# The front of an adaLN block on eight cores: loads reordered, the value weight scaled in pieces with a late shift, norm passes on GpSimd, the gate bias on TensorE

## The chip, the cores and the metric

The kernel runs on one Trainium2 chip, on all 8 NeuronCores with the same program; each core has one batch element of 2048 tokens by 1024 features. The metric is the device time in microseconds of the slowest core. TensorE multiplies matrices into PSUM, VectorE and ScalarE do elementwise work and empty PSUM, GpSimd does elementwise work from SBUF and issues the loads that cast float32 to bfloat16, and SyncE issues the plain loads and stores.

## What is computed

```python
mod = (_silu(L0_c) @ L0_wmod).reshape(L0_c.shape[0], 6, 1, -1)
sa, ca, ga, sb, cb, gb = (mod[:, 0], mod[:, 1], mod[:, 2], mod[:, 3], mod[:, 4], mod[:, 5])
ga = (2 * (ga >= 0) - 1) * jnp.maximum(jnp.abs(ga), 0.25)   # gb in the same way
h = _layernorm(x, axis=-1) * (1 + ca) + sa
x = x + ga * _L0_attn_ref(h, w_qkv, proj, w_out, b_out)
h = _layernorm(x, axis=-1) * (1 + cb) + sb
x = x + gb * _L0_ffn_ref(h, gamma_x, gamma_slot, slot_embeds, w1, w2)
```

The attention has 8 heads of 128 and a window of 7 tokens. Queries and keys go through `proj` to 64 features and `elu(.) + 1`; the scores of the window weigh the values, are divided by their sum, and the result goes through `w_out` and gets `b_out`. The second part (a soft mixture of slots with two large matrices) is the longer one and is not touched by the change.

## The kernel before

The program has two blocks. The block "front" computes everything up to the normed input of the second part, and the block "moe" the rest; the blocks are separated, so nothing of "moe" starts before the last engine has left "front". Each engine runs its own list of instructions in the order in which it is written; semaphores, counted up by instructions and loads, are all that ties the lists together. NT = 16 tiles of 128 tokens, NA = 17 windows of 122 queries, NS = 21 steps, DJ = 8 feature chunks.

The front has four stages. In the first, GpSimd's queue issues the casting loads in order: the projection, the halves of the scale `ca_w` (2 MiB each in float32), those of the shift `sa_w`, four pieces of the value weight (1 MiB each), then the key and query weights. SyncE loads x tiles 0 to 2, the small constants and then the other tiles into four buffers `xr`. TensorE turns scale and shift into columns (`col_mod`, line 480), multiplies the shift by the value weight (line 629), and VectorE then scales the weight in place by 1 + ca (line 810).

The second stage is the value loop, 17 turns (lines 635 and 813). In turn i TensorE computes `values(i)`, 2 halves of 8 products of 512 columns (line 508), transposes tile i+2 (`turn_n`, line 497), and in later turns folds the query/key weights with `proj` (`fold`, `bias`). VectorE evicts both halves with the shift's row added (line 816), then runs `norm1(i+3)` (line 698), `stats(i+4)` (line 686), `aggr(i+4)`, and scales folded weights. ScalarE computes the root of each tile's variance (`root1`, lines 910 and 913) and evicts the transposes. `norm1` writes the normed tile that `turn_n` reads, and its end (`n_ok`) lets SyncE load the tile four further on.

The third stage has eight units of queries and keys for the first 512 tokens: eight products (line 542), an exponential on ScalarE (936), a clamp on GpSimd (430), and a combination on VectorE (716). Two row products `ga` give the gate. The fourth is a pipeline of 21 steps (lines 656, 841, 974 and 452). Step s has two more units (s below 12), one row product of the second modulation (`cs`, s below 4, whose weights pass one after the other through the one buffer `cs_w`, loaded by GpSimd at line 470), the scores of window s (566), masked by VectorE (754), sums (578) and weighted values (589) of window s-1, whose reciprocals ScalarE computes (`z_log` 945, `z_inv` 951) and with which VectorE evicts (`out_evict`, 768), and the output projection of tile s-3 in two halves (604), which VectorE adds to x (`project_evict`, 782). GpSimd has added the gated bias to x before (`add_gab`, 437). Tile t1 = s-4 gets its second norm: mean (845), x minus mean times scale (854), square sum on ScalarE (980), root (994, 997), shift and root in one pass on VectorE (867) giving h, its square sum on ScalarE (1005). Tile t2 = s-5 gets the root of that (984, 990), is scaled by GpSimd (`to_xn`, 447), transposed (613) and evicted (1013).

All query/key units, gate and modulation rows and projections share three PSUM banks in turn, in the order of `_g_order`; `g_mm` counts their products and `g_ev` their evictions.

## Time and profile before

| | us |
|---|---|
| median of three runs (1883.42 to 1908.62) | 1883.71 |
| the profiled execution | 1884.74 |
| its span on the slowest core (cores: 1874.2 to 1883.2) | 1883.2 |
| first value product | 66.11 |
| first query/key product of the first 512 tokens | 139.88 |
| last instruction of the front | 363.65 |

Engines over the whole span: TensorE 92% busy, VectorE 59%, ScalarE 35%, GpSimd 23%. In a list of groups each line gives the line of the kernel, the engine, the operation, the tile written and those read, the shapes, the count, the busy time, the mean duration, and how long the engine was idle just before, with who ended that idle time. In a timeline each line begins with the start and the duration in us, and a bracket at its end holds the idle time before it and its releaser. The granted clock is a share of 2.4 GHz: 1.00 is 2.4 GHz, 0.50 is 1.2 GHz. Ends of matmuls are modelled, so the pace of a run of them is read from their starts.

### The profile page before, as it was taken

How to read it: one execution, taken by the hardware profiler on the slowest of the kernel's cores; microseconds unless marked ns; L12 is line 12 of the kernel's file. 1: busy time of each engine (PE TensorE's matmuls, PEld its weight loads, DVE VectorE, ACT ScalarE, POOL GpSimd, SP SyncE). 2: the span in 40 equal slices, each digit the busy share in tenths (PEclk: the TensorE clock that was granted, in tenths of full speed). 3: DMA queues.
4: the chain of work that ended last, by engine and by line, in shares of the span. 5: the costliest groups of instructions: out<-in, count | busy, mean ns of one | idle time of the engine just before them, and what ended most of it. 6: DMA issues, size and time to landing. Idle time of an engine off the chain costs nothing.

```text
span 1883.2 us, 25302 instructions; the slowest of 8 cores (1874.2 to 1883.2 us)
## 1 busy us (share of the span) xinstructions
PE 1726.4 (92%) x8805; PEld 813.5 (43%) x8978; DVE 1106.4 (59%) x1282; ACT 660.7 (35%) x1051; POOL 441.9 (23%) x270
## 2 busy tenths in 40 slices
PE   1697887589999999999999999999999999999997
PEld 1353343234444444444444444444444444444443
DVE  1474687476666766564446443634273435599992
ACT  1242477554334434313531253025401550232230
POOL 2003455200000000000364035503470338000000
PEclk9998899789999999999999999999999999999998
DMA  9965325599999999563464446353554447697821
GB/s 170 219 147 83 85 103 149 143 247 263 249 253 258 267 244 257 207 220 122 147 219 166 164 163 220 144 170 144 209 193 151 157 171 250 182 291 238 252 90 45
DMA packets 92827, 350.72 MB, mean 186 GB/s; under 512 B 7200, under 2 KB 48544, under 8 KB 75296
## 3 DMA queue, kind: packets, MB, share of 16 engines
q1 hardware_dynamic: 73552, 265.18, 42.2%
q0 software_dynamic: 19152, 83.91, 21.1%
q8 instruction: 76, 1.25, 0.3%
q14 instruction: 47, 0.39, 0.1%
HBM read 300.85 MB, written 94.37 MB: 210 GB/s over the span
## 4 chain that ended last, share of the span: by engine, by line
PE 67%; DMA 4%; POOL 4%; DVE 2%; issue 2%; ACT 1%; DVEq 0%; SPq 0%; ACTq 0%; POOLq 0%
PE bank L1434 20%; PE bank L1525 16%; PE bank L1568 11%; PE bank L1425 9%; PE bank L1400 8%; DMA rm_rep<-slot_embeds 4%; POOL reg_h L1304 4%; PE bank L1412 1%; DVE z_sl L1794 1%; ACT reg_h L1939 1%; DVE reg_a L1666 0%; DVE m_run L1651 0%; DVEq L1656 0%; POOL reg_a L1290 0%; PE bank L1544 0%
## 5 line engine op out<-in xcount | busy, mean ns | idle before, releaser
L1400 PE MATMUL bank<-xn_fm,reg_h 128*128 128x512 bf16 x1004 | 230.0, 385 | 12.4 <-ACT reg_h L1939 8.8
L1425 PE MATMUL bank<-reg_a,xn_tm 128*128 128x512 bf16 x994 | 222.4, 379 | 2.1 <-DVE reg_s L1676 0.5
L1434 PE MATMUL bank<-xn_fm,reg_f 128*128 128x512 bf16 x880 | 198.7, 379 | 1.8 <-DVE reg_s L1676 1.0
L1400 PEld LDWEIGHTS bank<-xn_fm,reg_h 128*128 128x128 bf16 x1024 | 101.4, 99 | 135.2 <-issue 18.8
L1973 ACT ACTIVATE reg_h<-m_run 128x512 bf16<-128x512 f32 x128 | 80.1, 626 | 204.2 <-DVE m_run L1722 136.3
L1425 PEld LDWEIGHTS bank<-reg_a,xn_tm 128*128 128x128 bf16 x1024 | 98.9, 98 | 115.0 <-issue 1.5
L1644 DVE TENSOR_REDUCE nmx<-reg_h 128x1 f32<-128x2048 f32 x32 | 73.1, 2286 | 121.0 <-ACT reg_h L1939 121.0
L1434 PEld LDWEIGHTS bank<-xn_fm,reg_f 128*128 128x128 bf16 x896 | 87.5, 98 | 107.0 <-issue 1.8
L1290 POOL TENSOR_TENSOR reg_a<-xn_tm 128x2048 bf16<-128x2048 bf16 x16 | 65.1, 4069 | 279.6 <-ACT xn_tm L1973 279.6
L1733 DVE TENSOR_TENSOR m_run<-m_run,bank 128x512 f32<-128x512 f32 x64 | 44.0, 688 | 137.8 <-PE bank L1434 137.8
L1525 PE MATMUL bank<-reg_f,reg_h 128*128 128x512 bf16 x502 | 111.6, 379 | 2.4 <-POOL reg_h L1304 1.9
L1939 ACT ACTIVATE reg_h<-bank,rscale_all 128x512 f32<-128x512 f32 x128 | 82.1, 684 | 77.5 <-PE bank L1400 74.6
L1434 PE MATMUL bank<-xn_fm,reg_s 128*128 128x512 bf16 x442 | 102.3, 379 | 0.3
L1434 PE MATMUL bank<-xn_fm,reg_a 128*128 128x512 bf16 x436 | 101.6, 379 | 0.6
L1946 ACT ACTIVATE reg_e<-reg_h,nmx 128x2048 bf16<-128x2048 f32 x32 | 64.1, 2003 | 84.5 <-DVE nmx L1644 84.5
L1272 POOL DMA_DIRECT2D reg_f<-w x32 | 17.1, 543 | 312.0 <-DMA w_s<-reg_f 162.7
L1525 PEld LDWEIGHTS bank<-reg_f,reg_h 128*128 128x128 bf16 x512 | 50.0, 98 | 62.8 <-issue 2.8
L508 PE MATMUL fb<-wvo,xn_fm 128*128 128x512 bf16 x261 | 62.8, 389 | 13.6 <-DVE wvo L810 13.0
L1727 DVE TENSOR_TENSOR m_run<-m_run,bank 128x512 f32<-128x512 f32 x64 | 44.0, 688 | 52.9 <-ACT m_run L1965 52.9
L1312 POOL TENSOR_TENSOR reg_h<-reg_h 128x2048 bf16<-128x2048 bf16 x16 | 74.1, 4659 | 0.6
L1651 DVE TENSOR_TENSOR m_run<-m_run,reg_h 128x2048 f32<-128x2048 f32 x31 | 70.7, 2282 | 0.0
L1304 POOL TENSOR_TENSOR reg_h<-reg_a,reg_h 128x2048 bf16<-128x2048 bf16 x16 | 67.1, 4223 | 2.1 <-PE bank L1525 2.1
(248 smaller groups left out, 2879.7 us busy)
## 6 DMA issues: line engine op xcount, KB each, us to landing
L_sp<-reg_h SPq DMA_DIRECT2D x32, 1024.0 KB, 16.4
reg_f<-w_s SPq DMA_DIRECT2D x16, 1792.0 KB, 8.1
xr<-x SPq DMA_DIRECT2D x32, 512.0 KB, 5.0
reg_f<-w POOLq DMA_DIRECT2D x32, 512.0 KB, 15.3
reg_f<-w_s SPq DMA_DIRECT2D x8, 2048.0 KB, 9.3
xn_tm<-L_sp SPq DMA_DIRECT2D x16, 1024.0 KB, 14.6
reg_a<-L_sp SPq DMA_DIRECT2D x16, 1024.0 KB, 12.6
rm_rep<-slot_embeds SPq DMA_DIRECT2D x28, 512.0 KB, 18.7
```

The source lines that it names most:

```text
L1290: e.tensor_tensor(hs1[:, a:z], h21[:, a:z], h22[:, a:z], ALU.add).then_inc(mix_ok, 1)
L1304: e.tensor_tensor(h11[:, a:z], hs1[:, a:z], h11[:, a:z], ALU.subtract).then_inc(mix_ok, 1)
L1312: e.tensor_tensor(h12[:, a:z], h12[:, a:z], h11[:, a:z], ALU.subtract).then_inc(mix_ok, 1)
L1400: mm = e.matmul(bank[nb][:, 0:512], se_g[(i // 4) % 2][:, c:c + 128], xn_fm[:, j * N + nb * 512:j * N + (nb + 1) * 512], start=(j == 0), s ...
L1425: mm = e.matmul(bank[6 + n % 2][:, 0:512], xn_tm[:, nt * D + dt * 128:nt * D + (dt + 1) * 128], a_tm[q % 2][:, nt * 512:(nt + 1) * 512], s ...
L1434: mm = e.matmul(bank[bk][:, 0:512], lhs1(u, g_ % 2, pr, kk), rhs1[pr][:, kk * 512:(kk + 1) * 512], start=(first and kk == 0), stop=(kk == ...
L1525: mm = e.matmul(bank[bk][:, 0:512], lhs2[pr][:, c:c + 128], ring[u % 4][:, m * 512:(m + 1) * 512], start=(pr in (1, 2, 7) and m == 0), sto ...
L1568: mm = e.matmul(bank[2 * (i % 3) + half][:, 0:512], w_blk[b % 3][:, s * CB + ti * 128:s * CB + (ti + 1) * 128], proc_at(s, half), start=(s ...
L1644: e.tensor_reduce(nmx[:, i:i + 1], l_sb[i % 2], AX.X, ALU.max, negate=True).then_inc(nm_ok, 1)
L1651: e.tensor_tensor(m_run[:], m_run[:], l_sb[i % 2], ALU.max).then_inc(m_ok, 1)
L1939: e.activation(l_sb[i % 2][:, nb * 512:(nb + 1) * 512], bank[nb][:, 0:512], AF.Copy, scale=rscale_all[:, i:i + 1]).then_inc(l_cp, 1)
L1973: e.activation(dst[:, g_ * 512:(g_ + 1) * 512], src, AF.Gelu).then_inc(ha_ok, 1)
```

## The change

The casting loads are reordered: scale, value weight, shift, projection, key weight. The value weight is loaded into `wv_raw` and scaled piece by piece into `wvs`, and the first value products wait for each piece. The shift's columns are computed in turn 5 of the value loop, its product with the raw weight follows in turn 6 (`value_shift`), the first seven value tiles are evicted without it and GpSimd adds it later (`add_bias`), and the other tiles get it at eviction. The value products join the three rotating banks. `norm1` moves from VectorE to GpSimd. Tiles 0 to 3 are normed and transposed ahead of the loop, and the transposes of turn i are those of tile i+4; folds begin in turn 9 instead of 6. The loads of the gate need no wait any more; the four `cs` rows get buffers of their own, two are computed ahead of the steps and two in step 3. The units of queries and keys are spread as three, three, two and none over steps 0 to 3. In the steps GpSimd no longer adds the gated bias; TensorE does, with a product of the identity and the bias row that opens each projection. In return GpSimd multiplies by the root and adds the shift (`modulate`), which VectorE did in one pass. ScalarE computes both roots of a step in one pair of instructions, and `z_inv` of the first half stands ahead of the square of h. The core of the diff:

```diff
+BVI = 6
+FOLD0 = 9
+QK_AT = {0: [(1, 0), (1, 1), (1, 2)], 1: [(1, 3), (1, 4), (1, 5)], 2: [(1, 6), (1, 7)]}
+for _s in range(4, 12):
+    QK_AT[_s] = [(_s // 4 + 1, 2 * (_s % 4)), (_s // 4 + 1, 2 * (_s % 4) + 1)]
...
@@ -400,75 +427,118 @@
...
             def _(e):
-                e.dma_start(proj_bf[:], dr["proj"][:]).then_inc(proj_in, 16)
                 for h in range(2):
                     e.dma_start(ca_w[:, h * 4096:(h + 1) * 4096], dr["wmod"][1, h]
                                 ).then_inc(ca_in[h], 16)
+                for p in range(4):
...
-                    e.dma_start(sa_w[h][:, 0:4096], dr["wmod"][0, h]).then_inc(sa_in[h], 16)
-                for p in range(4):
-                    e.dma_start(wvo[:, p * 2048:(p + 1) * 2048],
-                                dr["wv"][:, p * 2048:(p + 1) * 2048]).then_inc(wv_in[p], 16)
...
+                def norm1(i):
+                    e.wait_ge(r1_ok, i + 1)
+                    if i >= 2:
+                        e.wait_ge(nt_mm, i - 1)
+                    e.tensor_scalar(n_bf[i % 2][:], xr[i % 4][:], mv[:, 2 * i:2 * i + 1],
+                                    r1[:, i:i + 1], ALU.subtract, ALU.mult).then_inc(n_ok, 1)
+
+                def add_bias(i):
+                    if i == 0:
+                        e.wait_ge(g_ev, G_NO[("bv", 1)] + 1)
+                    e.tensor_tensor(v_at(i, 0, D), v_at(i, 0, D), bv_row[:], ALU.add
...
+                def load_row(k):
+                    e.dma_start(cs_w[k], dr["wmod"][4 - k // 2, k % 2]
+                                .rearrange("p (k n) -> p k n", n=1024)).then_inc(cs_in[k], 16)
...
+                def modulate(s):
+                    t = s - 4
+                    e.wait_ge(rs_okf, s - 3)
+                    e.wait_ge(a_ok, t + 1)
+                    if t == 0:
+                        e.wait_ge(g_ev, G_NO[("cs", 3)] + 1)
+                    if t >= 2:
+                        e.wait_ge(xn_ok, t - 1)
+                        e.wait_ge(sqh_ok, t - 1)
+                    e.tensor_scalar(h_t[t % 2], a_t, rs[:, 2 * s:2 * s + 1], 1.0,
+                                    ALU.mult, ALU.mult).then_inc(ar_ok, 1)
+                    e.wait_ge(ar_ok, t + 1)
+                    e.tensor_tensor(h_t[t % 2], h_t[t % 2], sbr, ALU.add).then_inc(h_ok, 1)
+
+                def to_xn(s):
+                    t = s - 5
+                    e.wait_ge(rs_okf, s - 3)
+                    e.tensor_scalar(v_at(t, 0, D), h_t[t % 2], rs[:, 2 * s + 1:2 * s + 2],
+                                    2.0 ** 20, ALU.mult, ALU.mult).then_inc(xn_ok, 1)
+
...
-                e.dma_start(cs_w, dr["wmod"][4, 0]).then_inc(cs_in, 16)
+                for h in range(2):
+                    e.dma_start(ga_w[h], dr["wmod"][2, h].rearrange("p (k n) -> p k n", n=1024)
+                                ).then_inc(ga_in[h], 16)
+                for i in range(NA):
+                    if i + 4 < NT:
+                        norm1(i + 4)
+                    if i > BVI and i - BVI - 1 <= BVI:
+                        add_bias(i - BVI - 1)
                 e.wait_ge(f_mm, 8)
-                for h in range(2):
-                    e.dma_start(ga_w[h], dr["wmod"][2, h]).then_inc(ga_in[h], 16)
...
+                                ).then_inc(wv_in[p], 16)
+                e.wait_ge(f_mm, 16)
+                load_row(3)
                 for u in range(8):
-                    phi_min(u)
+                    phi_min(0, u)
+                e.wait_ge(g_mm, G_NO[("ga", 0)] + 1)
+                load_row(2)
+                e.wait_ge(gg_ok, 2)
+                e.wait_ge(k_in, 112)
+                e.tensor_tensor(gab[:], b_out, ga_row[:], ALU.mult).then_inc(gab_ok, 1)
                 for s in range(NS):
-                    if s < 12:
-                        phi_min(8 + 2 * s)
+                    units = qk_at(s)
+                    if 0 <= s - 4 < NT:
+                        square_mean(s - 4)
+                    if units:
+                        phi_min(*units[0])
                     if s >= 5:
-                        to_xn(s - 5)
-                    if s < 12:
-                        phi_min(9 + 2 * s)
-                    if s == 0:
-                        e.wait_ge(gg_ok, 2)
-                        e.wait_ge(k_in, 112)
-                        e.tensor_tensor(gab[:], gab[:], bvga[:], ALU.mult).then_inc(gab_ok, 1)
-                    if s in (1, 2):
-                        fold_out(2 * s + 2)
-                        fold_out(2 * s + 3)
-                    if 2 <= s < 2 + NT:
-                        add_gab(s - 2)
+                        to_xn(s)
+                    for b, u in units[1:]:
+                        phi_min(b, u)
+                    if 0 <= s - 4 < NT:
+                        modulate(s)
                     if s < 3:
-                        e.wait_ge(g_mm, G_NO[("cs", s)] + 1)
-                        e.dma_start(cs_w, dr["wmod"][4 if s == 0 else 3, (s + 1) % 2]
-                                    ).then_inc(cs_in, 16)
+                        fold_out(5 + s)
...
                 def project(t, half):
-                    no = G_NO[("p", t, half)]
...
+                        e.wait_ge(wo_okp, 3)
+                        e.wait_ge(gab_ok, 1)
                     if half == 0:
                         e.wait_ge(o_evf, t + 2)
+                    e.matmul(bk[:, 0:512], ident_bf[:], gab[:, half * 512:half * 512 + 512],
+                             start=True, stop=False)
                     for h in range(H):
                         c = ((h % 2) * 4 + h // 2) * 1024 + (t * 128) % 1024
-                        mm = e.matmul(fb[no % 3][:, 0:512], attn[:, c:c + 128],
-                                      wvo[:, h * D + half * 512:h * D + half * 512 + 512],
-                                      start=(h == 0), stop=(h == H - 1))
...
                 def turn_xn(t):
...
                 for i in range(NA):
                     values(i)
-                    if i + 2 < NT:
-                        turn_n(i + 2)
...
+                    if i + 4 < NT:
+                        turn_n(i + 4)
+                    if i == BVI - 1:
+                        col_mod(sa_w, sa_in, fb[6])
+                    if i == BVI:
+                        e.wait_ge(sa_ok, 1)
+                        value_shift(0)
+                        value_shift(1)
+                    if i > FOLD0:
+                        bias(2 * (i - FOLD0) - 2)
+                        bias(2 * (i - FOLD0) - 1)
+                    if i >= FOLD0:
+                        fold(2 * (i - FOLD0))
+                        fold(2 * (i - FOLD0) + 1)
...
@@ -670,6 +750,9 @@
                         denom(s - 1, 1)
                     if 3 <= s < 3 + NT:
                         project(s - 3, 1)
+                    if s == 3:
+                        for k in (2, 3):
+                            row_mod(("cs", k), cs_w[k], cs_in[k], 32)
                     if s >= 5:
...
+                def value_evict(i, half):
+                    no = G_NO[("v", i, half)]
+                    e.wait_ge(g_mm, no + 1)
+                    dst = v_at(i, half * 512, (half + 1) * 512)
+                    if i <= BVI:
+                        e.tensor_copy(dst, fb[no % 3][:, 0:512]).then_inc(g_ev, 1)
+                    else:
+                        e.tensor_tensor(dst, fb[no % 3][:, 0:512],
...
+                    e.wait_ge(wv_in[j // 2], 16)
+                    e.tensor_scalar(wvs[:, j * D:(j + 1) * D], wv_raw[:, j * D:(j + 1) * D],
                                     oneca[:, j:j + 1], None, ALU.mult).then_inc(wv_ok, 1)
...
                 for i in range(NA):
...
                     for half in range(2):
-                        e.wait_ge(v_mm, 2 * i + half + 1)
...
-                                        ).then_inc(v_ev, 1)
-                    if i + 3 < NT:
-                        norm1(i + 3)
+                        value_evict(i, half)
                     if i + 4 < NT:
                         stats(i + 4)
-                        aggr(i + 4)
...
-                        e.scalar_tensor_tensor(nv[:, t1:t1 + 1], m2[:, t1:t1 + 1],
-                                               m2[:, t1:t1 + 1], qx[:, t1:t1 + 1],
-                                               ALU.mult, ALU.subtract).then_inc(nv_ok, 1)
-                    if s < 12:
-                        phi(s // 4 + 1, 2 * (s % 4))
-                    if 0 <= t1 < NT:
-                        e.wait_ge(r2_ok, t1 + 1)
-                        e.wait_ge(a_ok, t1 + 1)
-                        if t1 >= 2:
-                            e.wait_ge(xn_ok, t1 - 1)
-                        e.scalar_tensor_tensor(h_t[t1 % 2], a_t, r2[:, t1:t1 + 1], sbr[:],
-                                               ALU.mult, ALU.add).then_inc(h_ok, 1)
-                    if s < 12:
-                        phi(s // 4 + 1, 2 * (s % 4) + 1)
+                        e.wait_ge(mq_ok, t1 + 1)
+                        e.scalar_tensor_tensor(vq[:, 2 * s:2 * s + 1], qx[:, t1:t1 + 1], 1e-5,
+                                               m2q[:, t1:t1 + 1], ALU.add, ALU.subtract
+                                               ).then_inc(nv_ok, 1)
+                    for b, u in units:
+                        phi(b, u)
                     if s < NA:
                         mask_s(s)
...
+                            e.wait_ge(nv_ok, t1 + 1)
+                        if t2 >= 0:
+                            e.wait_ge(mx_ok, t2 + 1)
+                        a, z = rs_cols(s)
+                        e.activation(lq[:, a:z], vq[:, a:z], AF.Ln).then_inc(lq_ok, 1)
+                        e.wait_ge(lq_ok, s - 3)
+                        e.activation(rs[:, a:z], lq[:, a:z], AF.Exp, scale=-0.5
+                                     ).then_inc(rs_okf, 1)
+                    for b, u in units[1:]:
+                        phi_exp(b, u)
                     if 1 <= s <= NA:
                         z_log(s - 1, 0)
+                        z_inv(s - 1, 0)
                     if 0 <= t1 < NT:
                         e.wait_ge(h_ok, t1 + 1)
                         e.activation(trash[:], h_t[t1 % 2], AF.Square, scale=1.0 / 32,
                                      accum_out=qh[:, t1:t1 + 1]).then_inc(sqh_ok, 1)
                     if 1 <= s <= NA:
-                        z_inv(s - 1, 0)
                         z_log(s - 1, 1)
                         z_inv(s - 1, 1)
                     if t2 >= 0:
```

## Rows read from the trace of the kernel before

**Rows 1.** Stages: us; PE, PEld, DVE, ACT, POOL busy; TensorE clock; DMA share; GB/s
```profile
71.80:139.88 68.08, 66.45 (x550) 36.60 (x560) 51.92 (x100) 27.79 (x54) 1.57 (x3) 1.00 0.76 172
139.88:213.60 73.72, 52.82 (x255) 23.11 (x261) 34.14 (x51) 18.57 (x28) 28.98 (x30) 0.86 0.47 72
213.60:291.30 77.70, 69.09 (x465) 34.01 (x473) 64.45 (x123) 58.22 (x117) 43.60 (x31) 1.00 0.32 109
291.30:342.30 51.00, 35.69 (x232) 18.12 (x233) 38.91 (x77) 38.52 (x78) 27.54 (x14) 0.90 0.65 169
342.30:363.65 21.35, 5.78 (x39) 3.25 (x37) 10.04 (x25) 13.98 (x31) 3.35 (x3) 0.69 0.22 90
```

**Rows 2.** Timeline, start: start us, duration us, engine, line, what, count, idle before
```profile
27.54 1.01 PE L497 MATMUL fb<-ident_bf_s,n_bf 128*128 128x128 bf16 x8 [1.26 <-ACT xn_fm L918]
...
38.59 0.99 PE L486 MATMUL fb<-silu_rep,reg_h 128*128 128x1 bf16 x32 [6.63 <-DMA reg_h<-wmod]
...
62.49 3.26 DVE L810 TENSOR_SCALAR wvo<-wvo,oneca 128x1024 bf16<-128x1024 bf16 x8
...
66.11 5.88 PE L508 MATMUL fb<-wvo,xn_fm 128*128 128x512 bf16 x16 [13.02 <-DVE wvo L810]
```

**Rows 3.** Timeline of one turn of the value loop
```profile
98.85 1.28 DVE L686 BATCH_NORM_STATS2 bst<-xr 128x6 f32<-128x512 f32 x2
...
100.54 0.30 ACT L910 ACTIVATE lnv<-mv,eps_col 128x1 f32<-128x1 f32 x1 [0.94 <-DVE mv L692]
...
100.71 3.62 PE L508 MATMUL fb<-wvo,xn_fm 128*128 128x512 bf16 x15
...
100.93 0.20 ACT L913 ACTIVATE r<-lnv 128x1 f32<-128x1 f32 x1
```

**Rows 4.** Groups by line: shapes, count; busy us, mean ns; idle before, releasers
```profile
L816 DVE TENSOR_TENSOR xn_tm<-fb,bvga 128x512 bf16<-128x512 f32 x32 | 21.6, 684 | 15.3 <-PE fb L508 15.2
...
L447 POOL TENSOR_SCALAR xn_tm<-ah,xs 128x1024 bf16<-128x1024 f32 x16 | 17.9, 1117 | 40.4 <-ACT xs L990 40.4
```

**Rows 5.** GpSimd's add, line 437: duration ns least, median, most; first and last start
```profile
L437 POOL TENSOR_TENSOR xr<-xr,gab x16: 2332/2361/3339, 191.2 to 337.2; 128x1024 f32<-128x1024 f32 x16
```

**Rows 6.** Single microseconds: length, PE busy, granted clock, DMA share, GB/s
```profile
190.00:191.00 1.00, 0.00 (x0) 0.60 0.01 0
...
197.00:198.00 1.00, 1.00 (x6) 0.99 0.38 49
...
203.00:204.00 1.00, 0.00 (x0) 0.93 0.33 66
...
207.00:208.00 1.00, 1.00 (x11) 0.87 0.00 0
```

**Rows 7.** Timeline: two products that waited for their weights
```profile
191.06 3.57 PE L551 MATMUL fb<-ah,silu_rep 128*128 128x512 bf16 x8 [5.58 <-DMA ah<-wmod]
...
204.98 2.81 PE L551 MATMUL fb<-ah,silu_rep 128*128 128x512 bf16 x7 [4.38 <-DMA ah<-wmod]
```

**Rows 8.** Groups by line: row products of the modulation
```profile
L551 PE MATMUL fb<-ah,silu_rep 128*128 128x512 bf16 x31 | 11.8, 548 | 20.0 <-DMA ah<-wmod 19.1 <-DVE bvga L730 1.0
```

**Rows 9.** Timeline of one late step, s = 16
```profile
325.79 1.06 ACT L980 ACTIVATE trash<-xr 128x1024 bf16<-128x1024 f32 x1 [0.35 <-DVE xr L782]
...
327.98 0.20 ACT L997 ACTIVATE r<-lr 128x1 f32<-128x1 f32 x1
...
328.42 1.36 DVE L867 SCALAR_TENSOR_TENSOR ah<-ah,r,sbr 128x1024 f32<-128x1024 f32 x1 [0.92 <-ACT r L997]
...
329.88 1.06 ACT L1005 ACTIVATE trash<-ah 128x1024 bf16<-128x1024 f32 x1 [1.09 <-DVE ah L867]
...
332.17 0.61 ACT L951 ACTIVATE rz_f<-rz_f 128x488 f32<-128x488 f32 x1
...
333.47 0.68 DVE L782 SCALAR_TENSOR_TENSOR xr<-fb,xr 128x512 f32<-128x512 f32 x1
```

**Rows 10.** Loads of x tiles in the first 110 us, issue to landing
```profile
DMA to landing us min/median/max: 3.8/11.3/22.7
```

## What I expect before the changed kernel has run

> **What bounds the kernel now.** I read the stages first. The first matmul of the queries and keys starts at 139.88 us, the last projected half tile is evicted at 342.3 us, and the front ends at 363.65 us. The first value product starts at 66.11 us [rows 2]. From 71.80 to 139.88 us TensorE is busy 66.45 of 68.08 us, so the value loop is bound by TensorE. From 139.88 to 213.60 us it is busy only 52.8 of 73.7 us. The eight steps from 213.60 to 291.30 us take 9.71 us each and hold VectorE for 8.1 us of each. The late steps leave TensorE a third idle, and the tail is a chain of short links [rows 1]. What follows the front is not edited and reads what the front has left; I carry it over unchanged.
>
> Next I read where the idle time ends. The start waits for the cast loads: the second shift half is used at 38.59 us, and the value weight comes behind it and is scaled from 62.49 us, after x tile 3 has come late [rows 2]. The row products of the modulation wait 19.1 us for their weights, because one buffer serves four loads in turn [rows 8]. The third thing to see is a pipeline that costs nothing today. Statistics of a tile (line 686) run while TensorE is in the middle of later products; norm1 and the transposes come one and two turns after them, and the 16 products of a turn start without a gap [rows 3].
>
> **The start.** Eight MiB of casting loads end at 38.5 us today, scale and shift [rows 2]; behind the scale the value weight is as large as the shift. So its last quarter lands at 38.5 us. Two of the eight scalings are then left (3.26/8 = 0.41 us each, rows 2, with hand-overs 1.2 us), then one cold product and the eight of the second half at 0.43 us (eight in 3.57 us, rows 7): values(0) ends at 43.6 us. The tiles 0 to 3 are there by then. Tile 4 is asked for at 38.5 us; a tile takes 3.8 to 22.7 us, median 11.3 us [rows 10], the long ones behind the constants, which are now sent later. Every later tile has four turns, so I cost the x loads at nothing; without that cover tile 4 adds up to 6 us once.
>
> **The value loop.** Here the change puts work in series. On VectorE stats(i+4) stands behind value_evict(i,1), which needs the last product of values(i). TensorE has turn_n(i+4) right behind values(i) and may not pass it, and all of values(i+1) is queued behind it. Its pause is therefore the whole chain: hand-over 0.1, eviction 0.68 [rows 4], statistics to the root's end 98.85 to 101.13 = 2.28 us [rows 3], hand-over 0.17, norm1 on GpSimd 1.12 (no row; nearest is the same shape on line 447, rows 4; between VectorE's 0.8 and GpSimd's two-input 2.36 us of rows 5), hand-over 0.24. That is 4.6 us, in each of the turns i = 0 to 11. Lower end 4.3, upper 5.8 us; I take 4.6.
>
> What the pause does to the clock: TensorE was idle for 5.58 and 4.38 us ahead of two row products [rows 7], and the granted clock fell to half during both waits, at 190.2 and 203.9 us. It rose again at 197.0 and 207.3 us, that is 6.0 and 2.3 us after work began again [rows 6], 4.2 us on the mean. A turn has 16 products (3.45 us at 2.4 GHz from rows 3, 6.83 at 1.2 GHz from rows 7) and eight transposes (1.01 us at the low clock, rows 2, about half at the high one). So a turn lasts 4.6 + 3.9 = 8.5 us at the high clock throughout, 4.6 + 7.8 = 12.4 at the low one, and in between 4.6 + 4.2 + (7.84 - 4.2)/2 = 10.6 us. I take 10.6, since both waits of that length brought the clock down. 12 turns: 127.2 us.
>
> Around them: the shift's 64 one-column products now inside the loop 2.0 us (0.99 us per 32, rows 2), value_shift 3.5 us, folds and biases of turns 9 to 11 2.6 us, four turns without statistics at 4.4 us = 17.7 us, the last folds and biases 2.6 us (bias(14) and bias(15) now wait for their evictions). The sum is 43.6 + 127.2 + 28.4 = 199.2 us for the first query/key product, against 139.88: **+59.3 us**. add_bias (7 adds of about 2.1 us on GpSimd) lies in the pauses of turns 7 to 13. It costs nothing while GpSimd is idle there (1.57 busy of 68 us, rows 1).
>
> **From there to the first projected tile,** 73.7 us before. The waits of 19.1 us go [rows 8]: the loads of the gate and of cs 0 and 1 are issued well ahead, cs 2 and 3 have their own buffers and about 20 us. Three products started at the low clock (3.57 us, rows 7, against 1.9) give 4.9 us (1.9 is eight of rows 3). Evicting cs 2 and 3 behind project(0) puts about 2.3 us in front of the first step. Three units in steps 0 and 1 only reorder. **-21.7 us.**
>
> **The steps.** VectorE loses line 867 (1.36 us, rows 9), GpSimd loses the add of the gate bias (2.36 us, rows 5) and gets a multiply (1.12 us) and an add (2.36 us); TensorE gets two products of 0.22 us, hidden in its gaps. But h is on the loop's own cycle: ScalarE squares it before z_log(1) and z_inv(1), out_evict waits for these, and project_evict(1), which starts the next step, waits in VectorE's queue behind out_evict. In a late step ScalarE starts the square of x at 325.79, has the root at 328.18, h is ready at 329.78 and the last eviction ends at 334.15: 8.5 us with the hand-over [rows 9]. In the new order after the root: to_xn 1.12, multiply 1.12, add 2.36 and hand-overs 0.45 make h ready 7.4 us after the square's start, not 4.0; z_inv(0) now lies ahead of it (-0.5 us). That is +2.9 us a step: 5 steps 14.1 us, the short one at s = 17 2.9 us. With query/key units: 2.4 us to the root (one Exp of 0.67 within), hand-over 0.18, to_xn 1.12, a clamp 0.61, multiply 1.12, add 2.36, hand-overs 0.26, square 1.2, z_log and z_inv 1.35, eviction and project_evict 1.5 = 12.1 us against 9.71: 8 steps **+19.1 us**. For the add both ends are 2.33 and 3.34 us [rows 5]; the high ones stand beside line 867, which is gone, so I take the low one; the high end adds 13 us.
>
> The Trainium skill (GPSIMD Engine Reference, Engine selection) sends two-input elementwise work to VectorE, as GpSimd is about twice as slow. The page has 4497 ns for an add of 2048 columns, an estimate of 2.25 us for this one; by it the sum would be some 2 us lower, and the row's 2.36 us is used. The same page (Key points) warns of contention with VectorE instructions that have two SBUF inputs. The trace agrees, 3.34 against 2.33 us on one line; if that rule bound every add, the sum would be 13 us higher.
>
> **The tail.** After the last but one project_evict(1) come 21.35 us [rows 1]. The square of x(15) now waits behind a square of h that is 3.4 us later and two squares of slot rows, and h(15) takes 3.3 us more: 28.5 us, **+7.2 us**.
>
> **Sum:** 59.3 - 21.7 + 19.1 + 14.1 + 2.9 + 7.2 = +80.9 us on the profiled execution's 1884.7 us (span 1883.2). That execution is 1.0 us above the median of the runs, so I forecast **1965 us**.
>
> **Rivals.** (a) The forecast: chance 0.50. (b) The clock holds through the pauses, turns of 8.5 us: 1965 - 25 = 1940 us; against it are the two falls in waits as long; 0.14. (c) It stays low, turns of 12.4 us: 1987 us; against it are the rises after 6.0 and 2.3 us of work, inside a turn's 7.8; 0.10. (d) The longer step chain is hidden, because another link set the step: 1965 - 36 = 1929 us. For it speaks that VectorE, not the chain, was fullest in the first eight steps; against it the late steps, where the chain is all there is; 0.10. (e) The other side: the statistics do not hold TensorE up. The place is line 686's successor in the value loop; it decides if TensorE's pause per turn is near 0 and a turn stays at 3.9 us: 12 x 6.7 = 80 us less, 1885 us, no change. It would need stats(i+4) to run before the end of values(i), which VectorE's queue forbids as I read it; 0.10. With (d) as well: 1849 us, 0.04. (f) The new order does not bring the weight earlier, some 10 us: 1975 us; 0.02.
>
> **Numbers.** A measurement of this kernel tells about 2% from no change: 1846 to 1921 us. The case of (e) with (d) lies at the lower line and counts half to each side of it. Faster is 0.02 from it and 0.01 that I take off the forecast for what I do not see, 0.03. Same is 0.10 + 0.02 = 0.12. Slower is the rest, 0.85. The range runs from 1920 to 1995 us: it reaches past (d) and (c) and the high end of the add, and leaves out the two cases of (e). The forecast's own range, from a chain of 4.3 to 5.0 us and a rise after 2.3 to 6.0 us, is 1950 to 1980 us.
>
> **What the profile would show.** Start: first value product near 38 us, with waits for the scaling. Value loop: 12 pauses of about 4.6 us ahead of the transposes, released by GpSimd's norm1, the granted clock low at the head of each turn, the first query/key product near 199 us. If the pauses are there at full clock, (b); if TensorE runs through, (e). Modulation rows: no wait for DMA. Steps: 12.1 and 11.4 us, ScalarE's square of h waiting for GpSimd. The forecast fails most if the statistics turn out to be ahead of TensorE.

## The result and the profile after

The changed kernel takes 2031.9 us (median), the kernel before 1883.9 us: a ratio of 1.075, with an interval of 1.064 to 1.086. I had forecast 1965 us, in a range of 1920 to 1995 us. The sign was right, the size was little more than half of it: +81 us forecast, +148 us measured. The profiled execution took 2032.4 us, its span on core 1 is 2030.8 us. In some executions the cores of one die are slowed as a whole; the ratios are formed without them, and of e1 to e4 they leave one execution each, the profiled one, whose time is given.

All of it is in the front. It ends at 512.5 us instead of 363.65 us, which is +148.8 us; what follows it takes as long as before. The stages of after, in the columns of [rows 1]: the value loop up to the first query/key product, from there to the first projected tile, nine steps, five steps, the tail:

```profile
61.10:255.40 194.30, 105.39 (x627) 50.84 (x626) 46.58 (x88) 26.61 (x52) 62.74 (x24) 0.73 0.35 75
255.40:314.15 58.75, 55.10 (x245) 23.37 (x245) 34.66 (x52) 18.45 (x28) 22.68 (x24) 0.78 0.48 72
314.15:427.40 113.25, 97.52 (x545) 44.87 (x543) 60.36 (x127) 63.17 (x114) 51.55 (x51) 0.83 0.24 84
427.40:484.66 57.26, 38.51 (x212) 18.64 (x209) 25.75 (x61) 30.94 (x56) 24.97 (x22) 0.80 0.60 145
484.66:512.50 27.84, 7.74 (x42) 3.99 (x40) 10.28 (x25) 12.98 (x27) 10.99 (x9) 0.62 0.11 43
```

The value loop is the first line. TensorE was busy for 66.45 of 68.08 us of it before; now it is busy for 105 of 194 us, and the DMA share has fallen from 0.76 to 0.35: nothing is at its limit there. One turn of it in the timeline (start us, duration us, engine, line, what, idle before), with the first value product ahead of it:

```profile
55.13 6.48 PE L584 MATMUL fb<-wvs,xn_fm 128*128 128x512 bf16 x16 [14.92 <-DMA proj_bf<-proj]
...
83.19 1.01 PE L566 MATMUL fb<-ident_bf_s,n_bf 128*128 128x128 bf16 x8 [7.25 <-POOL n_bf L448]
...
84.00 5.74 PE L584 MATMUL fb<-wvs,xn_fm 128*128 128x512 bf16 x16
...
89.84 0.69 DVE L780 CAST xn_tm<-fb 128x512 bf16<-128x512 f32 x1 [1.43 <-PE fb L584]
90.45 1.28 DVE L769 BATCH_NORM_STATS2 bst<-xr 128x6 f32<-128x512 f32 x2
91.83 0.21 DVE L773 BATCH_NORM_AGGREGATE mv<-bst 128x2 f32<-128x12 f32 x1
92.13 0.29 ACT L994 ACTIVATE lnv<-mv,eps_col 128x1 f32<-128x1 f32 x1 [6.81 <-DVE mv L773]
92.52 0.20 ACT L997 ACTIVATE r<-lnv 128x1 f32<-128x1 f32 x1
92.95 3.78 POOL L448 TENSOR_SCALAR n_bf<-xr,mv,r 128x1024 bf16<-128x1024 f32 x1 [10.01 <-ACT r L997]
...
96.98 1.01 PE L566 MATMUL fb<-ident_bf_s,n_bf 128*128 128x128 bf16 x8 [7.25 <-POOL n_bf L448]
```

Read it from 89.84 on: the last value eviction, the statistics, the root, the pass on GpSimd, and only then the transposes, one after the other with no overlap. That is the series the forecast described; in [rows 3] the same statistics ran under the products. Two things were not in it. The pass takes 3.78 us, where I had 1.12. And the first product at 55.13 us waited 14.92 us for `proj`, a weight that the products don't read: the program has TensorE wait for it once, ahead of the whole loop.

In the steps the groups (window 314 to 484 us) show the other chain:

```profile
L489 POOL TENSOR_TENSOR ah<-ah,csr 128x1024 f32<-128x1024 f32 x14 | 32.9, 2351 | 2.1
L486 POOL TENSOR_SCALAR ah<-ah,rs 128x1024 f32<-128x1024 f32 x14 | 15.6, 1117 | 0.5
```

and who waited for whom there (us, times, longest):

```profile
ACT n_bf L1084 <- POOL ah L489: 49.0, 14, 3.9
```

The second normalization's h is two passes, 1.12 and 2.35 us, and ScalarE's square of h (line 1084) waits 49.0 us for them in 14 steps, 3.5 us each; it waited 1.09 us for VectorE's single pass in [rows 9].

### The profile page after: what moved, and what is told of

Same layout as the page of the kernel before. It is cut to its first block, busy times and chain, and to the rows that moved or that the text cites. A ratio compares the mean times of both kernels' runs of the same rounds, so it can differ in the third digit from the quotient of the medians.

```text
span 2030.8 us, 25582 instructions; the slowest of 8 cores (2019.7 to 2030.8 us)
## 1 busy us (share of the span) xinstructions
PE 1800.8 (89%) x9010; PEld 837.8 (41%) x9010; DVE 1082.3 (53%) x1253; ACT 656.1 (32%) x1019; POOL 525.9 (26%) x324
## 4 chain that ended last, share of the span: by engine, by line
PE 65%; POOL 4%; DMA 2%; DVE 1%; issue 1%; ACT 1%; DVEq 0%; SPq 0%; ACTq 0%; POOLq 0%
PE bank L1512 19%; PE bank L1603 15%; PE bank L1646 10%; PE bank L1503 10%; PE bank L1478 9%; POOL reg_h L1382 3%; DMA rm_rep<-slot_embeds 2%; PE bank L1490 1%; DVE z_sl L1872 1%; ACT reg_h L2017 0%; POOL reg_a L1368 0%; DVE reg_a L1744 0%; PE bank L1622 0%; DVE m_run L1729 0%; DVEq L1734 0%
## 5 line engine op out<-in xcount | busy, mean ns | idle before, releaser
L2051 ACT ACTIVATE reg_h<-m_run 128x512 bf16<-128x512 f32 x128 | 80.1, 626 | 204.1 <-DVE m_run L1800 136.2
L566 PE MATMUL fb<-ident_bf_s,n_bf 128*128 128x128 bf16 x128 | 16.0, 306 | 122.6 <-POOL n_bf L448 99.6
L1811 DVE TENSOR_TENSOR m_run<-m_run,bank 128x512 f32<-128x512 f32 x64 | 44.0, 687 | 137.8 <-PE bank L1512 137.8
L584 PE MATMUL fb<-wvs,xn_fm 128*128 128x512 bf16 x272 | 87.7, 494 | 14.9 <-DMA proj_bf<-proj 14.9
L448 POOL TENSOR_SCALAR n_bf<-xr,mv,r 128x1024 bf16<-128x1024 f32 x16 | 61.1, 3821 | 145.8 <-ACT r L997 144.4
L690 PE MATMUL fb<-wvs,reg_h 128*128 128x512 bf16 x256 | 75.1, 447 | 0.0
```

The source lines that it names most:

```text
L584: mm = e.matmul(bk[:, 0:512], xn_fm[:, c:c + 128], wvs[:, j * D + half * 512:j * D + half * 512 + 512], start=(j == 0), stop=(j == DJ - 1))
L690: mm = e.matmul(bk[:, 0:512], attn[:, c:c + 128], wo[:, h * D + half * 512:h * D + half * 512 + 512], start=False, stop=(h == H - 1))
L2051: e.activation(dst[:, g_ * 512:(g_ + 1) * 512], src, AF.Gelu).then_inc(ha_ok, 1)
```

## The experiments

The names e1 to e10 are kernels made from the changed one, b1 and b2 from the one before. What follows the front took up to 10 us longer on the slowest core in some of e1 to e4, so the stretches carry the comparison there. The table gives the start of the first value product, of the first query/key product, and of the first and the last eviction of a projected half tile, then the time, all in us.

| kernel | value | query/key | first tile | last tile | time |
|---|---|---|---|---|---|
| before | 66.1 | 139.9 | 210.8 | 347.0 | 1883.9 |
| after | 55.1 | 255.4 | 310.9 | 490.0 | 2031.9 |
| e1 pass on VectorE | 54.4 | 210.4 | 261.6 | 441.1 | 1993.1 |
| e2 proj first | 38.5 | 242.5 | 293.8 | 473.3 | 2018.3 |
| e3 statistics ahead | 55.3 | 168.4 | 220.2 | 400.4 | 1952.4 |
| e4 forms of the pass | 55.6 | 223.6 | 274.8 | 454.1 | 2006.5 |
| e5 h on VectorE | 55.4 | 252.5 | 303.8 | 445.6 | 1989.0 |
| e6 e2 + e3 + late loads | 37.7 | 145.2 | 197.6 | 377.8 | 1923.5 |
| e7 fast form | 56.7 | 216.3 | 267.7 | 447.4 | 1995.2 |
| e8 e5 + e6 + e7 | 35.9 | 137.0 | 188.8 | 330.5 | 1870.4 |
| e9 e5 + e6, pass on VectorE | 39.0 | 146.5 | 198.3 | 341.1 | 1881.1 |
| e10 e8, tile 4 early | 35.0 | 126.3 | 177.7 | 319.4 | 1859.4 |
| b1 before, pass on GpSimd | 69.5 | 148.0 | 217.2 | 356.1 | 1896.5 |
| b2 before, h on GpSimd | 67.7 | 141.7 | 211.4 | 388.6 | 1930.7 |

**e1: the pass back on VectorE, still in series.**

```diff
 # VectorE, turn i
   stats(i + 4)
+  norm1(i + 4)
 # GpSimd, turn i
-  norm1(i + 4)
```

> The changed kernel with the normalizing pass of each x tile back on VectorE, in the same serial place (value evictions, statistics of tile i+4, normalization of tile i+4). Everything else as in the changed kernel. Theory A (the term I mis-sized is the pass on GpSimd, 3.8 us where I had 1.12): a turn of the value loop falls from 13.8 us by 3.0 us and a semaphore's hop to 10.6 to 10.8 us, 12 turns give 36 us, the whole 1990 to 1998 us. Rival B (the pause of 7.25 us ahead of the transposes is set by something else, a late x tile): the pass is shorter but the pause stays near 7 us, the whole 2025 to 2032 us.

The pass takes 0.81 us, the pause 4.23 us instead of 7.25, the first query/key product comes 45.0 us earlier, and the whole takes 1993.1 us, 38.8 less. Theory A. The pause did not go away, it only shrank by the pass.

```profile
64.71 1.01 PE L555 MATMUL fb<-ident_bf_s,n_bf 128*128 128x128 bf16 x8 [4.23 <-DVE n_bf L768]
75.41 0.61 PE L555 MATMUL fb<-ident_bf_s,n_bf 128*128 128x128 bf16 x8 [4.23 <-DVE n_bf L768]
```

The 45.0 us are more than theory A's 36, as the products ran faster too: after seven of the twelve pauses the transposes take 0.61 us instead of 1.01, so the clock was still at its upper level, and the turns without other work last 10.0 to 10.7 us.

**e2: proj's load first.**

```diff
 # GpSimd's queue
+  dma proj
   dma scale, value weight, shift
-  dma proj
```

> The changed kernel with only the load of proj put back at the head of GpSimd's queue, ahead of the casting loads. Theory A (the first value product at 55.1 us waits for proj alone, which now lies behind the two shift loads): the first value product starts at 40 to 43 us, the whole 12 to 15 us shorter, 2017 to 2020 us. Rival B (moving it delays the value weight by as much, or the value loop is bound elsewhere at its head): first product after 50 us, the whole within 3 us of 2032.

Theory A: the first value product starts at 38.5 us, a little ahead of its range, and the whole takes 2018.3 us. But of the 16.6 us at the start only 12.9 reach the first query/key product. The timeline of TensorE shows what took the place of the wait:

```profile
38.52 4.84 PE L584 MATMUL fb<-wvs,xn_fm 128*128 128x512 bf16 x16
59.05 1.01 PE L566 MATMUL fb<-ident_bf_s,n_bf 128*128 128x128 bf16 x8 [15.69 <-POOL n_bf L448]
```

The first pause is 15.69 us, not 7.25: VectorE waits 7.9 us more for x tile 4. The wait for `proj` had covered that.

**e3: the statistics two turns ahead.**

```diff
 # VectorE (ScalarE's roots likewise)
+stats(4); stats(5)          # ahead of the loop
 # turn i
-  stats(i + 4)
+  stats(i + 6)
```

> The changed kernel with statistics and roots of the x tiles two turns further ahead (tiles 4 and 5 before the loop, tile i+6 in turn i), so that the chain eviction, statistics, root, normalization on GpSimd, transposes is no longer in series inside one turn. The normalizing pass stays on GpSimd at 3.8 us. Theory A (the order of the chain is the cause, GpSimd's speed only adds to it): a turn is then the longer of TensorE's work (3.9 to 4.6 us at full clock) and GpSimd's 3.8 us pass, 12 turns of about 4.6 us, first query/key product at about 140 us instead of 255 us, the whole near 1917 us. Rival B (GpSimd itself becomes the bound, with 3.8 us and in turns 7 to 13 the added 2.1 us, or the reload of the x tiles, which waits for the pass): turns of 6 to 7.5 us, the first query/key product at 160 to 175 us, the whole 1937 to 1952 us.

The numbers are rival B's (168.4 us, and 1952.4 us at the edge of its range), but the turns are not. B had them at 6 to 7.5 us each. The timeline shows turns of 3.90 us, TensorE's own time, although the pass still takes 3.78 us on GpSimd; then everything stands:

```profile
65.04 0.61 PE L566 MATMUL fb<-ident_bf_s,n_bf 128*128 128x128 bf16 x8
...
68.94 0.61 PE L566 MATMUL fb<-ident_bf_s,n_bf 128*128 128x128 bf16 x8
...
72.84 0.61 PE L566 MATMUL fb<-ident_bf_s,n_bf 128*128 128x128 bf16 x8
...
102.47 1.29 DVE L769 BATCH_NORM_STATS2 bst<-xr 128x6 f32<-128x512 f32 x2 [28.68 <-DMA xr<-x]
```

So the slow pass does not bound a pipelined loop in these turns. What bounds it next is an x tile that lands at 102.5 us; that x tiles could be what holds the loop B had named. The serial chain had hidden this: its turns of 13.8 us gave each tile all the time it needed.

**e4: the pass by itself.** Which form GpSimd executes was varied by tile. These forms leave out or change the normalization of tiles 4 to 15, so only the durations of the pass are read:

```diff
-tensor_scalar(n, x, mv, r, subtract, mult)
+tensor_scalar(n, x, r, 1.0, mult, mult)         # tiles 4, 5:   line 453
+tensor_scalar(n, x, mv, 1.0, subtract, mult)    # tiles 6, 7:   line 455
+tensor_scalar(n, x, r, r, mult, mult)           # tiles 8, 9:   line 457
+tensor_scalar(n, x, r, mv, mult, add)           # tiles 10, 11: line 459
+tensor_scalar(n, x, r, None, mult)              # tiles 12, 13: line 461
+tensor_scalar(n, x, r, 1.0, mult, add)          # tiles 14, 15: line 463
```

> The changed kernel with other forms of GpSimd's normalizing pass on tiles 4 to 15, to price the disputed pass by itself; these forms leave out or change the normalization, so the output is not the reference's and only the duration of one pass counts. Tiles 0 to 3: subtract a column, multiply by a column (as changed, 3.8 us). Tiles 4, 5: multiply by a column, multiply by an immediate. 6, 7: subtract a column, multiply by an immediate. 8, 9: multiply by two columns. 10, 11: multiply by a column, add a column. 12, 13: one multiplication by a column. 14, 15: multiply by a column, add an immediate. Theory A (the second column operand costs): 3.8 us for tiles 0 to 3 and 8 to 11, about 1.1 us for the others. Theory B (the kind of operation costs, add and subtract against multiply): 3.8 us for tiles 0 to 3, 6, 7, 10, 11, 14, 15, about 1.1 us for the rest. Theory C (the place costs: float32 input into this buffer beside VectorE's statistics): 3.8 us for all.

Groups of GpSimd (line, what, shapes, count; busy us, mean ns; idle before):

```profile
L451 POOL TENSOR_SCALAR n_bf<-xr,mv,r 128x1024 bf16<-128x1024 f32 x4 | 15.8, 3952 | 15.4 <-ACT r L1012 15.4
...
L455 POOL TENSOR_SCALAR n_bf<-xr,mv 128x1024 bf16<-128x1024 f32 x2 | 7.4, 3703 | 18.6 <-ACT r L1012 18.6
L461 POOL TENSOR_SCALAR n_bf<-xr,r 128x1024 bf16<-128x1024 f32 x2 | 5.7, 2844 | 15.0 <-ACT r L1012 15.0
...
L459 POOL TENSOR_SCALAR n_bf<-xr,r,mv 128x1024 bf16<-128x1024 f32 x2 | 2.4, 1194 | 25.2 <-ACT r L1012 25.2
L457 POOL TENSOR_SCALAR n_bf<-xr,r 128x1024 bf16<-128x1024 f32 x2 | 2.4, 1187 | 19.0 <-ACT r L1012 19.0
L463 POOL TENSOR_SCALAR n_bf<-xr,r 128x1024 bf16<-128x1024 f32 x2 | 2.2, 1119 | 16.5 <-ACT r L1012 16.5
L453 POOL TENSOR_SCALAR n_bf<-xr,r 128x1024 bf16<-128x1024 f32 x2 | 2.2, 1111 | 30.3 <-ACT r L1012 30.3
```

A second column costs 0.08 us (1187 against 1111 ns), so theory A falls, and C with it, since the place was the same. Of B the part on subtraction stands: with it the pass takes 3.7 us and more, with a multiplication first and an addition second 1.2 us. The row I had priced it from (line 447, 1.12 us, rows 4) is a multiplication, and that hid the difference. A single multiplication with no second operation takes 2.84 us, more than two of them; why is open.

**e5: h by one pass on VectorE.**

```diff
 # VectorE, step s, behind the first unit's phi
+scalar_tensor_tensor(h, a, root, shift row, mult, add)
 # GpSimd, step s
-tensor_scalar(h, a, root, 1.0, mult, mult)
-tensor_tensor(h, h, shift row, add)
```

> The changed kernel with the second normalization's tile h made by one fused pass on VectorE again (multiply by the root column, add the shift row), in place of GpSimd's two passes (1.1 and 2.36 us); everything else as changed. In the changed kernel the steps from the first projected tile to the last take 179 us, before they took 136 us. Theory A (the two passes on GpSimd sit in each step's chain, and ScalarE's square waits 59.5 us for them): 16 steps lose 2.2 to 2.7 us each, the stretch falls to 138 to 145 us, the whole to 1992 to 1997 us. Rival B (the joint root of two columns, or GpSimd's scaling into the product tile, sets the step): the stretch stays above 165 us, the whole above 2017 us.

1989.0 us, 43 less and a little past theory A's range; the stretch from the first to the last projected tile falls from 179.1 to 141.8 us. Theory A.

**e6: proj first, statistics ahead, and the gate weight and the constants loaded late.**

```diff
 # GpSimd, turn 9 of the value loop, not ahead of it
+  dma gate weight, halves 0 and 1
 # SyncE: seven constants behind x tile 15, not x tile 8
```

> The changed kernel with three edits: proj's load first, statistics two turns further ahead, and the two gate-weight loads and the seven small constant loads issued late in the value loop instead of at its head. With the statistics ahead alone, five turns ran at 3.9 us and then all engines stood for 28.7 us until an x tile landed, at 102.5 us. Theory A (the tile stood behind the gate-weight casting loads and the constants in the DMA queues): the stall is gone, the value loop starts at 38.5 us and turns take 3.9 to 4.5 us, first query/key product at 112 to 120 us, the whole 1887 to 1900 us. Rival B (the transfers that are left, two weights for the fold and the shift weight, still hold the x tiles back): a stall of 10 to 25 us stays in the loop, the first query/key product at 125 to 140 us, the whole 1900 to 1920 us.

The stall of 28.7 us is gone, which bears out that the tile stood behind these loads; they were moved together, so which of them held it is not shown. But the query/key products start at 145.2 us, past both expectations, and so is the whole with 1923.5 us. TensorE's waits in the loop (who waited for whom, us, times, longest) say why:

```profile
PE fb L568 <- POOL n_bf L448: 22.4, 6, 16.0
```

One wait of 16.0 us is tile 4 again, the one of e2. Of the other five, 6.4 us together, three (2.1 us) come behind a pass that had itself waited 0.9 to 1.3 us for a root, and its statistics for an x tile; ahead of the last two (4.3 us) GpSimd had no idle time, with the slow pass and the adds of `add_bias` one after the other. So x tiles are still late, as rival B had it: VectorE waits 26.8 us for them in all. The rest is a slip of mine: TensorE is busy for 82.5 us between its first value product and its first query/key product, and I had laid 74 to 81 us between them.

**e7: the fast form.** The same normalization in the same serial place, with the mean negated by VectorE (128x1, 0.15 us).

```diff
-tensor_scalar(n, x, mv, r, subtract, mult)
+tensor_scalar(n, x, nmv, r, add, mult)
```

> The changed kernel with the normalizing pass still on GpSimd, in its serial place, but as add the negated mean, multiply by the root (the negation is one more column operation on VectorE, 128x1), instead of subtract the mean, multiply. Same result. The run on forms gave 3.7 to 4.0 us to subtract and 1.1 to 1.2 us to multiply or to multiply and add. Theory A (only the subtraction is slow): the pass takes 1.1 to 1.2 us, a turn falls from 13.8 to 11.0 to 11.3 us, the whole near 1995 to 2001 us. Rival B (an addition or subtraction as the first of the two operations is what is slow): 3.7 us or more, the whole 2027 to 2033 us.

```profile
L451 POOL TENSOR_SCALAR n_bf<-xr,nmv,r 128x1024 bf16<-128x1024 f32 x16 | 19.4, 1214 | 151.3 <-ACT r L1003 151.3
...
78.76 0.65 PE L569 MATMUL fb<-ident_bf_s,n_bf 128*128 128x128 bf16 x8 [4.72 <-POOL n_bf L451]
89.23 0.86 PE L569 MATMUL fb<-ident_bf_s,n_bf 128*128 128x128 bf16 x8 [4.73 <-POOL n_bf L451]
```

Theory A: 1.21 us for the pass (first line, groups), 1995.2 us for the whole. This is the kernel I had forecast in the value loop: a pause of 4.7 us and turns of 10.5 us, where the working has 4.6 and 10.6.

**e8, e9: all mends, with the pass on GpSimd or on VectorE.** e8 is e5, e6 and e7 in one; e9 has `norm1(i + 5)` on VectorE between the evictions and the statistics of turn i.

> The changed kernel with all the mends together: proj's load first, statistics two turns ahead, gate-weight and constant loads late in the value loop, the normalizing pass on GpSimd in its fast form (add the negated mean, multiply), and h by one fused pass on VectorE. Theory A (the terms add, since they lie in different stretches): from the run with the first three, 1923.5 us, less 43 us for h and less 5 to 10 us because a faster pass frees an x buffer earlier in a loop whose turns of 4.9 us wait for x tiles: 1870 to 1881 us, 0.3 to 1% under the kernel before. Rival B (with the tiles still landing late, the fast form brings nothing and the rest of the changed front costs what it saved): 1881 to 1890 us, no difference to before.

> As the kernel with all mends, but with the normalizing pass on VectorE (0.81 us), one turn ahead of its transposes, so that of the changed front stay the early value weight, the late shift, the gate bias on TensorE and the new order of loads. Theory A (once the chain is pipelined, the engine of the pass decides nothing; the landing of the x tiles does): within 5 us of the kernel with all mends. Rival B (VectorE, with evictions, statistics and the pass in one queue, frees the x buffers later): 5 to 15 us longer than it.

e8 takes 1870.4 us, 0.992 of the kernel before (0.990 to 0.993): theory A, the terms add. e9 takes 1881.1 us (0.996, 0.994 to 0.999), 10.7 more than e8. That is rival B's range, but hardly its reason: VectorE waits 18.9 us for x tiles in e9's loop and 27.1 us in e8's. e9's first query/key product comes 9.5 us later. 3.1 us of that are a later start, its longest wait ahead of the transposes is 17.1 us where e8 has 13.7, and it has another of 7.1 us that e8 has not. (In turn, three turns that take 3.9 us in e9 take 4.5 to 5.0 in e8.)

```profile
97.46 2.12 DVE L754 TENSOR_SCALAR n_bf<-xr,mv,r 128x1024 bf16<-128x1024 f32 x1
100.24 10.49 POOL L447 TENSOR_TENSOR xn_tm<-xn_tm,bv_row 128x1024 bf16<-128x1024 bf16 x5
102.19 9.11 DVE L754 TENSOR_SCALAR n_bf<-xr,mv,r 128x1024 bf16<-128x1024 f32 x1
111.63 1.01 PE L541 MATMUL fb<-ident_bf_s,n_bf 128*128 128x128 bf16 x8 [7.08 <-DVE n_bf L754]
113.89 0.80 DVE L754 TENSOR_SCALAR n_bf<-xr,mv,r 128x1024 bf16<-128x1024 f32 x1
```

Beside five adds of `add_bias` on GpSimd, VectorE's pass of 0.80 us took 9.11 us, on every one of the eight cores, and ended 0.6 us after the last add. So in e9 the engine of the pass does matter, by what the other engine does beside it. No run takes the adds away to prove it.

**e10: x tiles 4 to 7 asked for at once.**

```diff
 # SyncE, ahead of x tile 4
-wait until the value weight has landed
```

> As the kernel with all mends, 1870.4 us, less one wait: x tiles 4 to 7 are asked for as soon as the pass has freed their buffers, no longer only after the value weight has landed. With all mends VectorE waits 12.0 and 4.4 us for tiles 4 and 5, and TensorE stands 13.7 us ahead of the transposes of tile 4. Theory A (the tile is late only because it is asked for late): the 13.7 us fall to under 5 us, the value weight lands 2 to 4 us later for the bytes that now move first, the whole 1858 to 1865 us. Rival B (all transfers share the same DMA engines, which are full from 30 to 60 us: what tile 4 gains the weight loses, or tile 4 waits behind the casting loads all the same): 1867 to 1873 us.

```profile
48.46 0.61 PE L554 MATMUL fb<-ident_bf_s,n_bf 128*128 128x128 bf16 x8 [0.37 <-POOL n_bf L450]
```

1859.4 us, 0.985 of before (0.983 to 0.987): theory A. The 13.7 us ahead of tile 4's transposes have become 0.4, while TensorE now waits 7.0 us in two pieces for the value weight.

**b1, b2: the two GpSimd parts put into the kernel before, one at a time.**

```diff
 # b1
-VectorE: norm1(i + 3), turn i
+GpSimd:  norm1(0) ... norm1(15), as each root is ready
 # b2
-VectorE: scalar_tensor_tensor(h, a, root, shift row, mult, add)
+GpSimd:  tensor_scalar(h, a, root, 1.0, mult, mult)
+GpSimd:  tensor_tensor(h, h, shift row, add)
```

> The kernel before with one part of the change alone: the normalizing pass of the x tiles moved from VectorE (0.81 us) to GpSimd, in the slow form of 3.8 us; the order of the statistics, the loads and all else as before. Theory A (what costs is the serial order; the pass alone, one to two turns ahead, hides behind TensorE's 3.9 to 4.4 us per turn): the value loop grows by 0 to 3 us, the whole 1884 to 1888 us. Rival B (GpSimd's 3.8 us and two handovers exceed a turn, since a tile's pass waits for the transposes of two tiles before and they for it): each of 14 turns grows by 1 to 4 us, the whole 1898 to 1940 us.

> The kernel before with one part of the change alone: the second normalization's h made by GpSimd in two passes (1.1 and 2.36 us), in place of VectorE's fused one. Nothing else changed. Theory A (these two passes in the chain of each step are the whole of the longer steps): the stretch from the first to the last projected tile grows from 136.2 us by 35 to 43 us, the whole to 1920 to 1930 us. Rival B (the longer steps need the changed order of the roots as well): the stretch grows by less than 20 us, the whole below 1908 us.

b1 takes 1896.5 us (ratio 1.005, 1.003 to 1.007): between the two. The pass takes 3.84 us, yet TensorE waits for it once, 2.4 us, and then works at the lower clock for over 3 us, so that the next 16 products take 5.09 us instead of 3.62; five turns in a row last 3.90 us. 3.4 us of the 8 are a later start of the loop. 2.7 us of these are an x tile that lands later, and whether the pass has a part in that is open. The other 0.8 us are the scaling of the value weight, 4.04 us instead of 3.26 beside a pass on GpSimd that takes 4.60 us there. The same pass in series cost 2.66 us in each of 12 turns. b2 takes 1930.7 us (1.024, 1.022 to 1.026), its stretch grows from 136.2 to 177.2 us: theory A, and nearly the same size from the other side as e5 (41.0 and 37.3 us).

## Why the forecast was too low

By its own steps, in the profiled executions. The forecast of the front is +80.9 us, the measured +148.8.

**The start: +18.0 us missed.** The step that failed is "values(0) ends at 43.6 us". It ends at 61.6 us (55.13 + 6.48). The weight was on time: its last pieces are scaled at 39.7 us, and e2 starts at 38.5 us. But TensorE waits for `proj` ahead of the value loop, and the change moved that load behind the shift. I had listed the new order of loads and followed the value weight, and not asked, for each load moved back, who waits for it first. "Tile 4 adds up to 6 us once" was too small as well: 8.4 us in e2, hidden in the changed kernel behind the wait for `proj`.

**The value loop: +38.2 us missed.** The mechanism was right: the chain in series, 12 pauses ahead of the transposes, GpSimd's pass as the last link. The term that was mis-sized is "norm1 on GpSimd 1.12". It took 3.78 us, 2.66 more, and the pause is 7.25 instead of 4.6 us; 12 turns make 31.8 us. Its upper bound was wrong too: I had closed the range with the two-input add of rows 5, since I took that for the slowest thing GpSimd does to such a tile. The remaining 6.6 us are a turn's work, 6.55 instead of 6.0 us: in the turn shown above the clock rose some 5.1 us after the work began, where I had 4.2. The granted clock over a whole turn was 0.75, and 0.83 in e7, where the pause is 4.7 us and the work 5.8. The extras around the turns were 28.2 us against 28.4, but that is partly luck: about 3 us of them are the clock of this core (below), in the last folds. Single microseconds of that turn (columns as in [rows 1]; the work began at 83.19 us):

```profile
87.00:88.00 1.00, 1.00 (x4) 0.43 (x3) 0.28 (x1) 0.00 (x0) 0.00 (x0) 0.50 0.99 151
88.00:89.00 1.00, 1.00 (x6) 0.38 (x4) 0.41 (x1) 0.00 (x0) 0.00 (x0) 0.86 0.97 165
95.00:96.00 1.00, 0.00 (x0) 0.00 (x0) 0.00 (x0) 0.00 (x0) 1.00 (x1) 0.55 0.75 192
```

**To the first projected tile: 6.7 us missed.** -15.0 instead of -21.7. No wait for the modulation rows is left, as forecast. About 4 us of the miss is the clock of this core (below): the same stretch, by the table, takes 55.5 us here and 51.2 to 52.4 us in e1 to e10.

**The steps: +5.7 us missed.** Forecast +36.1, measured 170.5 against 128.7 us, +41.8. The last six steps are 16.9 us longer against 17.0 forecast (by the working's own 2.9 us a step it should have been 17.4), with a period of 11.4 us as forecast; the steps with units have 12.3 us against 12.1. What I missed is the first one, 16.6 us: I had counted the evictions of `cs` 2 and 3, but not their 16 products, which stand on TensorE ahead of the next unit and take 4.2 us:

```profile
313.18 2.27 PE L633 MATMUL fb<-ah,silu_rep 128*128 128x512 bf16 x8
315.28 2.27 PE L633 MATMUL fb<-kphi,silu_rep 128*128 128x512 bf16 x8
317.38 4.38 PE L624 MATMUL fb<-xn_fm,reg_h 128*128 128x512 bf16 x16
```

The low end of the add was the right choice, 2.35 us. The Trainium skill (GPSIMD Engine Reference, Key points) warns of contention with VectorE's two-input instructions; the mean on this line is the undisturbed value, and by the high end the steps would have come out 7 us too long.

**The tail: 27.8 us against 28.5.**

Together 18.0 + 38.2 + 6.7 + 5.7 - 0.7 = 67.9 us, which is the gap. The rivals: (b) and (c), a clock that holds or stays low, did not come: the turn shown has it at 0.50 for about 7 of its 13.8 us and at 1.00 for the rest. (d) and (e) were wrong, and e5 and e3 show what they would have been worth, 43 and 80 us. The range failed because it took its high end from the clock, the add and the order of the loads, each with a bound near its forecast. It held no bound for a load that is late for somebody else.

What the gains of the change were is read from e8 against before. The value loop starts 30 us earlier, and the stretch from the first query/key product to the first tile shrinks from 70.9 to 51.8 us. Against this stand x tiles that now arrive late, and 5.5 us more in the steps. The early loads, the buffers for the modulation rows and the gate bias on TensorE were not tried one by one, so only their sum is known; nor was it tried how much of the 5.5 us lies in the joint root or in GpSimd's scaling.

## What to carry to other kernels

A price is a price for one operation: before a pass is moved to another engine, find a row of the same arithmetic there, not only of the same shape, and if there is none, let the upper bound be well above the slowest row at hand. For each load that moves back in a queue, name its first waiter and what is queued behind that waiter. A pass moved to another engine also meets what the other engines do beside it, as in e9. And a serial chain hides what is late beside it: with the chain gone, the x tiles were next (28.7 us in e3, 16.0 in e6, 13.7 in e8), so plan the second wait before removing the first.

## What the runs showed of the hardware

**Subtraction on GpSimd.** A 128x1024 pass from float32 to bfloat16 takes 3.7 to 4.0 us when it subtracts a column first, and 1.1 to 1.2 us when it multiplies twice, multiplies and adds, or adds the negated column and multiplies (e4, e7). One multiplication alone took 2.8 us. On VectorE the same subtraction takes 0.81 us. The Trainium skill (GPSIMD Engine Reference, Engine selection) calls one-input work on GpSimd roughly line-rate: the trace comes near that with 1.1 us for two multiplications, and not with the subtraction or the single multiplication.

**VectorE held up beside GpSimd.** In e9 a pass of 0.80 us from SBUF to SBUF took 2.12 and 9.11 us beside GpSimd's adds. In e8 two scalings of folded weights, a pair that later takes 0.60 us, took 4.24 us at 109.98 us beside three such adds. Evictions from PSUM kept their 0.69 us in the same stretches. It is no fixed price: in e1 a pass beside seven adds took 1.20 us. What decides between these was not tried.

**A third clock level on two cores.** In the query/key products at 256 to 272 us cores 0 and 1 were granted 0.81, neither of the two usual levels (0.50 and 1.00), and the others 1.00 (columns as in [rows 1]; core 0, then core 2):

```profile
256.00:272.00 16.00, 15.82 (x60) 6.64 (x61) 5.03 (x7) 4.81 (x7) 4.61 (x8) 0.81 1.05 156
...
256.00:272.00 16.00, 15.78 (x74) 6.94 (x71) 9.21 (x13) 4.13 (x6) 4.33 (x8) 1.00 1.05 158
```

The spans of these two are 2029.7 and 2030.8 us, of the other six 2019.7 to 2023.6, so it cost some 7 us of the result: against core 3, core 1 has 2.9 us more from its first to its last value product, and 4.2 us more from the first query/key product to the first projected tile. In none of the other kernels' profiles is it there in the same stretch. The Trainium skill (TensorE: Matmul & The Clock Gate, Part 1) describes a limiter that takes a whole die to 13/16, which is 0.81, once three of its cores run dense matmuls. The level agrees; that here it took two cores of four, and only in one kernel, does not follow from it and stays open.
